# Layer 0's attention batches written out on three engines, and no next norm after the last batch

## The diff under test

TensorE, ScalarE and VectorE get the code of the four batches, and of the two passes of six heads, one after the other in place of the loops (`Fori` makes a loop on the engine; `range` writes the code out). GpSimd's loops stay. In batch 3 there is no load of rows for a next batch, no statistics, no norm, no transposes and no key projection; the row of modulation values for it is not loaded either.

```diff
--- before.py
+++ after.py
@@ -174,7 +174,7 @@
 
 
 
-        MODA = MOD[:, :, :, :].rearrange("p l m e -> p (l m) e")[:, 0:2 * (B + 1), :].rearrange(
+        MODA = MOD[:, :, :, :].rearrange("p l m e -> p (l m) e")[:, 0:2 * B, :].rearrange(
             "p (b m) e -> p b m e", m=2)
         h0 = X
         mod_rows = at(8, 2, NMOD)[0:B]
@@ -482,9 +482,10 @@
 
             def attention_batch(b):
 
-                sp.wait_ge(s_hT0_ps, (b + 1) * G * C)
-                for g in range(G):
-                    load_batch((b + 1) % B, g)
+                if b < B - 1:
+                    sp.wait_ge(s_hT0_ps, (b + 1) * G * C)
+                    for g in range(G):
+                        load_batch(b + 1, g)
                 for t in range(b * TILES, (b + 1) * TILES):
                     transpose_probs(t)
                 sp.wait_ge(s_att, (b + 1) * T)
@@ -548,13 +549,12 @@
             for l in range(2):
                 sp.dma_start(mod_rows_dram[l], mod_rows[:, l, :]).then_inc(s_modst, 16)
             sp.wait_ge(s_modst, 32)
-            for b in range(1, B + 1):
+            for b in range(1, B):
                 sp.dma_start(MODA[:, b, :, :].rearrange("p m e -> p (m e)"),
-                             mod_rows_dram[0, b % B, 0:2 * E].partition_broadcast(P)).then_inc(s_moda, 16)
+                             mod_rows_dram[0, b, 0:2 * E].partition_broadcast(P)).then_inc(s_moda, 16)
             sp.wait_ge(s_ident, 1)
             for b in range(B):
                 attention_batch(b)
-            sp.wait_ge(s_h0, 2 * (B + 1))
             load_mod(0)
             sp.wait_ge(s_att, B * T)
             for n in range(2):
@@ -868,7 +868,7 @@
                         score_tile(b, h, hs, qt + LEAD)
                     elif hs < H0 - 1:
                         score_tile(b, h + 1, hs + 1, qt + LEAD - T)
-                    else:
+                    elif b < B - 1:
                         pe.wait_ge(s_p_lo, b * TILES + (TILES - T + qt))
                         transpose_first(b * G + G, qt + LEAD - T)
                     if qt >= LAG:
@@ -1162,7 +1162,7 @@
             for g in range(G):
                 transpose_first(0, g)
             project_qkv(0, range(4))
-            with pe.Fori(0, B) as b:
+            for b in range(B):
                 project_qkv(b, range(4, 12))
                 pe.wait_ge(s_q_lo, (b + 1) * C)
                 pe.wait_ge(s_v, b * 4 + 4)
@@ -1170,12 +1170,13 @@
                     score_tile(b, 0, 0, qt)
                 for h in range(2):
                     attention_head(b, h, h)
-                with pe.Fori(0, 2) as part:
+                for part in range(2):
                     for k in range(SPAN):
                         attention_head(b, part * SPAN + (2 + k), 2 + k)
                 for h in range(H0 - 2, H0):
                     attention_head(b, h, h)
-                project_qkv(b + 1, range(4))
+                if b < B - 1:
+                    project_qkv(b + 1, range(4))
                 for qt in range(T - LAG, T):
                     times_v(b, H0 - 1, H0 - 1, qt)
             pe.wait_ge(s_sums, B * TILES // 2)
@@ -1271,10 +1272,10 @@
                         exponentials(b, h, hs, qt + 1)
                     elif hs < H0 - 1:
                         exponentials(b, h + 1, hs + 1, 0)
-                    else:
+                    elif b < B - 1:
                         for g in range(G):
                             first_features(b * (G * C) + G * C, g)
-                    if hs == H0 - 1 and qt == 0:
+                    if hs == H0 - 1 and qt == 0 and b < B - 1:
                         first_roots(b + 2)
                     if ahead:
                         if qt == 0:
@@ -1478,7 +1479,7 @@
             act.wait_ge(s_table, 16 * NTABLE)
             for g in range(G):
                 first_features(0, g)
-            with act.Fori(0, B) as b:
+            for b in range(B):
                 for u in range(8):
                     oc, g = u % 2, (u % 4) // 2
                     act.wait_ge(s_qkv_ps, b * 12 + u + 1)
@@ -1502,7 +1503,7 @@
                 exponentials(b, 0, 0, 0)
                 for h in range(2):
                     attention_head(b, h, h)
-                with act.Fori(0, 2) as part:
+                for part in range(2):
                     for k in range(SPAN):
                         attention_head(b, part * SPAN + (2 + k), 2 + k)
                 for h in range(H0 - 2, H0):
@@ -1655,7 +1656,7 @@
             def next_norm(b, qt):
 
                 if qt == 0:
-                    dve.wait_ge(s_moda, 16 * B)
+                    dve.wait_ge(s_moda, 16 * (B - 1))
                 if qt < 2:
                     for j in range(TG * qt, TG * qt + TG):
                         first_centre(b + 1, j)
@@ -1670,7 +1671,7 @@
 
             def attention_head(b, h, hs):
 
-                next_stats, last_head = hs == H0 - 2, hs == H0 - 1
+                next_stats, last_head = hs == H0 - 2 and b < B - 1, hs == H0 - 1
                 for qt in range(T):
                     if next_stats:
                         if qt == 0:
@@ -1690,7 +1691,7 @@
                             sums(b, h, qt - LAG - 1, last_head)
                         elif hs > 0:
                             sums(b, h - 1, T - LAG, False)
-                    if last_head:
+                    if last_head and b < B - 1:
                         next_norm(b, qt)
                 if last_head:
                     sums(b, h, T - LAG, True)
@@ -2042,7 +2043,7 @@
             V_.drain()
             V_.memset(mod_tmp[:, 0, 0, 0:1], 0.0).then_inc(s_modrow, 1)
 
-            with dve.Fori(0, B) as b:
+            for b in range(B):
                 for i in range(C):
                     for edge in (0, S + 1):
                         V_.memset(K_raw[:, i, edge:edge + 1], 0.0)
@@ -2067,7 +2068,7 @@
                     largest(b, 0, 0, qt)
                 for h in range(2):
                     attention_head(b, h, h)
-                with dve.Fori(0, 2) as part:
+                for part in range(2):
                     for k in range(SPAN):
                         attention_head(b, part * SPAN + (2 + k), 2 + k)
                 for h in range(H0 - 2, H0):
```

## The computation

```python
# layer 0, B = 4 batches, S = 1024, E = 256, H = 16 heads of 16
mod = (silu(c) @ wmod).reshape(4, 6, 1, -1)
h = layernorm(x) * (1 + ca) + sa
Q, K, V = (h @ W.T + b, split into heads, for q, k, v)
scores = einsum('bhqd,bhkd->bhqk', Q, K) / sqrt(16)
scores = conv1d over keys, 16 heads in, 16 heads out, 3 taps, plus conv_b
out = softmax(scores) @ V
x = x + ga * (out @ Wo.T + bo)
# then layer 0's feed-forward part, layer 1's linear attention,
# and layer 1's mixture of 8 experts (top 2)
```

## Baseline

| what | us |
|---|---|
| median of three runs | 3231.16 |
| profiled execution, device time | 3231.75 |
| its span in the profile | 3230.0 |
| TensorE matmuls busy | 2849.3 (88%) |
| VectorE busy | 2273.9 (70%) |
| ScalarE busy | 1995.9 (62%) |
| GpSimd busy | 1997.1 (62%) |
| transposing DMA of one tile, issue to landing, median | 4.4 |
| instruction queue q8 | 161 packets, 2.64 MB |

### One profiled run, no edit

The page is one execution under the profiler, slowest core; times in us unless marked ns, Lnnn a source line. Parts: engine busy times, 40 slices in busy tenths (PEclk is TensorE's granted clock), DMA queues, the critical chain, the costliest instruction groups (busy, mean ns, idle before and its releaser), DMA issues.

```text
span 3230.0 us, 59927 instructions
## 1 busy us (share of the span) xinstructions
PE 2849.3 (88%) x20536; PEld 2208.8 (68%) x20536; DVE 2273.9 (70%) x4088; ACT 1995.9 (62%) x2645; POOL 1997.1 (62%) x1363
## 2 busy tenths in 40 slices
PE   7999998999998999998999996888898985599980
PEld 4777776777776777776777774555566664599980
DVE  4787887787886887886887883677766675355544
ACT  4787875787875887875887862444342332466651
POOL 2998991998982998973998960111221203677766
PEclk9999999999999999999999998999998997799995
DMA  4999996999996998985898984001010001777754
GB/s 148 181 197 185 199 197 130 189 199 182 197 195 126 197 169 147 158 153 112 157 157 149 158 148 122 7 20 40 32 54 1 33 7 43 251 232 230 232 159 148
DMA packets 1214545, 455.47 MB, mean 141 GB/s; under 512 B 1077024, under 2 KB 1187384, under 8 KB 1214272
## 3 DMA queue, kind: packets, MB, share of 16 engines
q1 hardware_dynamic: 1207136, 434.02, 64.7%
q0 software_dynamic: 7136, 17.90, 1.7%
HBM read 114.37 MB, written 68.99 MB: 57 GB/s over the span
## 4 chain that ended last, share of the span: by engine, by line
POOLq 34%; PE 26%; POOL 15%; issue 14%; DVE 5%; ACT 3%; DMA 1%; DVEq 1%; SPq 1%; ACTq 0%
POOLq L650 18%; POOLq L645 11%; POOL split L656 6%; POOL work L644 5%; PE pv_bank L940 3%; POOLq L663 3%; PE score_c L952 3%; PE pv_bank L997 2%; PE score_c L1014 2%; PE pv_bank L1093 1%; POOL work L749 1%; PE score_b L1093 1%; PE score_b L1094 1%; PE score_b L1095 1%; PE pv_bank L1095 1%
## 5 line engine op out<-in xcount | busy, mean ns | idle before, releaser
L844 PE MATMUL score_a<-split 128*128 128x512 f32 x2064 | 524.8, 404 | 36.8 <-issue 13.5
L844 PE MATMUL score_b<-split 128*128 128x512 f32 x2064 | 514.5, 398 | 18.8 <-POOL split L656 11.5
L844 PE MATMUL score_c<-split 128*128 128x512 f32 x2016 | 508.0, 401 | 24.1 <-POOL split L656 20.1
L644 POOL TENSOR_SCALAR work<-work,filt_h 128x1024 f32<-128x1024 f32 x180 | 512.9, 2849 | 10.2 <-issue 10.2
L844 PEld LDWEIGHTS score_a<-split 128*128 128x128 f32 x2064 | 380.7, 191 | 116.9 <-issue 37.4
L698 POOL TENSOR_TENSOR work<-work,bqkvu_row 128x1024 f32<-128x1024 f32 x32 | 77.6, 2424 | 600.9 <-ACT work L1190 600.9
L844 PEld LDWEIGHTS score_b<-split 128*128 128x128 f32 x2064 | 374.7, 188 | 94.1 <-issue 13.5
L844 PEld LDWEIGHTS score_c<-split 128*128 128x128 f32 x2016 | 369.6, 190 | 98.2 <-issue 17.3
L859 PEld LDWEIGHTS pv_bank<-V_head,arena 128*128 128x128 f16 x4096 | 227.7, 96 | 134.3 <-issue 131.4
L646 POOL TENSOR_TENSOR hT<-hT,work 128x1024 f32<-128x1024 f32 x128 | 306.4, 2394 | 14.1 <-issue 0.2
L859 PE MATMUL pv_bank<-V_head,arena 128*128 128x49 bf16 x4096 | 281.8, 186 | 2.0 <-DMA arena<-work 1.9
(11 more groups left out here) (307 smaller groups left out, 6641.0 us busy)
## 6 DMA issues: line engine op xcount, KB each, us to landing
work<-in_L_ffn_W_dram SPq DMA_DIRECT2D x117, 512.0 KB, 4.6
routed_rows_scratch<-KV SPq DMA_DIRECT2D x288, 128.0 KB, 2.8
work<-routed_rows_scratch SPq DMA_DIRECT2D x39, 256.0 KB, 4.1
expert_rows_scratch<-work SPq DMA_DIRECT2D x39, 256.0 KB, 4.1
arena<-work SPq DMA_TRANSPOSE x512, 4.4
X<-in_L_attn_query_dram SPq DMA_DIRECT2D x10, 512.0 KB, 6.7
heads_scratch<-work SPq DMA_DIRECT2D x4, 1024.0 KB, 5.4
arena<-heads_scratch SPq DMA_DIRECT2D x8, 512.0 KB, 3.8
```

Of the source, the lines that this page charges most:

```text
L644: nc.gpsimd.tensor_scalar(tap, K_raw[:, c, t:t + S], filt_h[i][:, c, t:t + 1], None, ALU.mult)
L844: last = mm(scores[lt % 3][:, ks], w[:, c, q], k[i][:, c, ks], start=(c == 0 and w is Q_hi and k is Kt_hi), stop=(c == C - 1 and w is Q_lo))
```

## On the chip

Change in run time: -1.5%.

The changed kernel takes 3183.84 us (median of four runs, 3179.62 to 3187.90) against 3230.90 us of the kernel before in the same comparison: a ratio of 0.985, 95% interval 0.9838 to 0.9863, or 47 us less. I had forecast 3201 us and a range that ended at 3186. The profiled execution took 3187.90 us, the slowest of the four; its span is 3186.1 us.

The account below looks back on a forecast made before the run. GpSimd was taken to bound the kernel inside a batch, TensorE's projections, ScalarE and VectorE between batches, VectorE and TensorE at batch 3's end. Terms of 14, 11 and 5 us summed to 30 us: 3201 us, range 3186 to 3216.

Parts of the forecast that it names:

- the third term: Inner loop's four turns and the register arithmetic for the waits: mostly hidden behind GpSimd, 5 us gained, an estimate.
- The 28.2 us between two heads: Inside a batch: GpSimd's copies for successive heads start 28.2 us apart, GpSimd busy or draining almost throughout, so it bounds.
- The three turns of the batch loop: Between batches: the jump, taken as waiting for code, lies on the path three times; removing it gains about 14 us.
- the 4.9 that were worked out: ScalarE before the first query projection: about 4.9 us of its 6.76 us idle time left for the batch loop's jump.
- The needless norm of batch 3: End of batch 3: dropping norm, transposes and key projection gains 5 us on VectorE and 6 before the last sum, together 11.
- The rival: Written-out streams not fetched ahead, each of 54 heads waiting 1 us: about 3255 us; slower by over 0.2% given 0.04.

## Afterwards

### Why the prediction was right in direction and too small

The main cause of the gain is that TensorE, ScalarE and VectorE no longer turn back in long loops. The largest part is the turn of the inner loop of six heads: it cost 4.7 to 6.0 us in each of the four batches, 21.5 of the 46.5 us that the attention stage gained in the two traces. With this loop alone put back on three engines the kernel takes 3204.99 us against 3183.84; with this loop alone written out in the kernel before it takes 3208.96 us against 3230.57 in the same comparison. With the batch loops written out as well it takes 3188.01 us, and without the needless norm 3183.84: by medians the three steps bring 22, 21 and 4 us.

**The step that failed** is the third term: the four inner turns and the waits' register arithmetic were put at 5 us, "mostly hidden behind GpSimd". The turns measured 21.5 us in the two traces, 22.2 us when put back; the register arithmetic can only be in the 1.7 us spread over all heads. GpSimd was rightly seen as the engine that sets the pace, but there was little slack behind it. The 28.2 us between two heads, on which the prediction rested, were read from a head that began with a slow tile (4.60 us, at a granted clock of 0.57); the heads elsewhere are 26.6 to 27.0 us apart, and TensorE's eight tiles, 3.23 to 3.27 us apart, take about 26 us of them. Some 0.7 us of room per head cannot take in a pause of 3.4 us or more. And the chain from TensorE's pause to GpSimd is short, in batch 0: the tile behind the pause is late, VectorE waits for it to take the largest values, ScalarE waits 4.91 us for those and makes the next keys' high part late, and GpSimd waits 4.52 us for that. In all sixteen turns of the four kernels that have this loop on TensorE, on VectorE or on both, the head grew by what TensorE's tiles came late, less 0.1 to 0.3 us.

**The turns are waits for code, as forecast for the batch loop.** This is shown for VectorE; for TensorE and for the batch loop it rests on the code packets. A loop of one memset and a drain at the same place on VectorE stood for 0.43 us between its passes, and the kernel took 3182.27 us, no more than without it; the loop of six heads on VectorE stood for 4.51 us, and the kernel took 3200.73 us. The code queue q14 brought 98 packets with that loop and 83 without, q8 152 with TensorE's loop and 143 without. With the inner loop written out and the batch loops kept they brought 153 (q8) and 109 (q14), with all loops written out 143 and 83; both of these kernels keep the needless norm. The Trainium skill, in "Advanced Engine Details and Errata", section "ISA Cache", gives an engine's instruction cache 32 KB, TensorE's 128 KB, in lines of 16 KB or 256 instructions. q8's packets agree with the line, 2.34 MB in 143; q14's are of 8 KB, 0.68 MB in 83, and for VectorE's code here the measured size counts. The same page of the Trainium skill, section "Control Flow Timing", has a compare-and-branch at about 108 ns; the short loop's 0.43 us, with the drain in it, is above that, and either is far below 4.5 us.

**Two pauses at once cost one.** TensorE's loop alone made the head-to-head times 18.2 us longer over four batches, VectorE's alone 20.2 us, all three engines' 22.2 us. Writing out one of these engines only would have brought little: 2 to 4 us by these figures. ScalarE's loop by itself was not tried.

**The second part of nearly every turn's cost is TensorE's clock.** By the windows of the kernel before (stretch, busy times of TensorE, its weight loads, VectorE, ScalarE, GpSimd, granted clock, DMA share, GB/s), around the inner turn of batch 0 and early in batch 1:

```profile
298.00:302.00 4.00, 0.64 (x2) 0.55 (x3) 1.35 (x4) 2.92 (x5) 3.54 (x5) 0.85 1.22 179
302.00:306.00 4.00, 4.00 (x29) 3.06 (x27) 1.47 (x2) 0.56 (x1) 3.85 (x2) 0.72 0.09 27
...
577.00:581.00 4.00, 3.77 (x10) 2.98 (x11) 0.37 (x1) 1.19 (x2) 3.57 (x8) 0.57 1.13 152
```

After TensorE stood still it ran part of the next 4 us at the lower of its two levels (1.2 and 2.4 GHz), and a tile took 4.36 us instead of 3.01. In the four batches of the kernel before, the tile behind the pause took 4.36, 5.48, 4.59 and 5.48 us: 7.9 of the 21.5 us are the clock. It happened whichever engine had paused: with VectorE's loop alone TensorE idled for 3.97 us and its next tile took 5.49 us. In one turn it did not happen: with TensorE's loop alone, in batch 2, TensorE idled for 3.09 us, the granted clock stayed at 1.00, the tile took 3.01 us, and the head grew by 3.0 us, where the other three turns of that run cost 4.3 to 6.1 us. The row at 577 us is the long head that misled the prediction; the same stretch of the changed kernel (568 to 572 us) has the full clock, and that head takes 26.6 us instead of 28.2.

**The three turns of the batch loop**, forecast at 14 us, brought 11.0 us in the gaps between batches of the two traces and 3.0 us in heads that follow, where the clock was low and which the forecast did not have. That this makes 14.0 us is partly luck: the gaps of the six kernels with the batches written out vary from 60.5 to 63.2 us, 62.2 in the mean, and the changed kernel's are among the longest. Against that mean the three gaps before are 13.7 us longer, so with the 3.0 the turns are worth some 17 us, an estimate, and 21 by the medians of 3208.96 and 3188.01 us (12 to 33 by the ends of the ratios' intervals). ScalarE's idle time before the first query projection fell from 6.76 to 1.92 us, a difference of 4.8 against the 4.9 that were worked out. But the wait for code is only part of it:

```profile
532.58 5.37 PE L821 MATMUL score_b<-hT,WqT 128*128 128x512 f32 x8 [3.23 <-issue]
```

in the timeline of TensorE before, and after:

```profile
525.41 3.68 PE L821 MATMUL score_b<-hT,WqT 128*128 128x512 f32 x8
```

TensorE stood still for 3.23 us, and its next projection took 1.7 us longer, at a granted clock of 0.62 from 532 to 536 us.

**The needless norm of batch 3**, forecast at 11 us, was worth 9.4 us in its stage: the time from the last head to the last sum fell from 46.94 to 37.56 us, and with the norm put back it was 46.94 us. Of the 9.4 us, 4.7 lie ahead of the last low half, where 5 were forecast, and 4.7 between it and the last sum, where 6 were. By the medians the kernel with the norm put back was only 4 us slower; in its profiled execution the gaps between batches were shorter, and whether they were in its other runs is not known.

**The rival**, written-out streams that are not fetched ahead, did not come: the changed kernel's heads are 26.6 to 27.0 us apart but for the first two, across the places where the inner loop turned too, and its code queues brought less, not more. A stream that goes straight on is brought in ahead of its use here even with the other DMA traffic of the attention.

The forecast of 3201 us was 17 us too high. The inner turns brought 16 to 17 us more than the 5 that were allowed. By the medians the batch turns brought some 7 more than forecast and the needless norm some 7 less, so that those two cancel, by luck.

### What to carry to other kernels

Before calling a pause hidden, compare the pace of the engine that leads with the time the next engine needs per step: here 26.7 against about 26 us, so a pause of 3.4 us on TensorE or of 4.5 us on VectorE came through almost whole, and nearly always brought a stretch at half clock with it. A loop with a long body pays at every turn (3 to 6.5 us here for six heads, 0.2 us for one small operation); look in the trace for an idle time with the releaser "issue" at the loop's first instruction, and for code packets that go away when the body is short. Such pauses on engines that wait for each other run side by side, so loops have to be written out on all of them together, here on TensorE and VectorE.

### What the runs showed that was not expected

- A pause of VectorE alone was enough to bring TensorE's clock down: 3.97 us of idle time, then a tile of 5.49 us instead of 3.01, at a granted clock of 0.50 from 301 to 305 us.
- The time from the last head of a batch to the first of the next varied by 2.7 us among kernels whose batch loops were written out (60.5 to 63.2 us), and the changed kernel's runs spread over 8 us. The needless norm, worth 9.4 us in its stage, showed as 4 us in the medians.
- The inner turn cost as much in batch 3 (5.9 us) as in batch 0 (4.7 us), although the blocks of zeros written out beside the transposes, 288 for the 512 tiles, have ended by then; they are not what makes the code late. What share the transposing transfers have in the 4.5 us was not tried.
